# Summing eight experts through accumulating DMAs, and three-pass half-precision second products for some expert pairs

### Which function is being tuned?

```python
x = x + conv(_ln_c(x))            # gated linear mixing over 256 positions; done in the earlier part of each turn
t = x.reshape(32, 256, 64)
xf = _ln_t(t).reshape(-1, 64)     # 8192 tokens of 64 channels
gate_logits = xf @ Wg + bg
top_w, top_i = jax.lax.top_k(gate_logits, 2)
w_dense = jnp.sum(one_hot(top_i, 8) * softmax(top_w)[..., None], axis=1)
out = zeros_like(xf)
for e in range(8):                # all eight experts are computed densely
    h = gelu(xf @ W1[e] + b1[e])  # hidden width 256
    out = out + w_dense[:, e:e+1] * (h @ W2[e] + b2[e])
return t + out
```

### What was edited?

Two things are changed. The sum over experts: in groups 0 to 6 VectorE weighs experts 0 and 1 straight into two accumulators, experts 2 to 7 are added to the accumulator of even or odd experts by accumulating DMAs that GpSimd issues, and GpSimd merges the two with one add; the last group still adds on GpSimd and VectorE. The accumulators are doubled over the groups. The second products: for the pairs (group, expert) listed in `SPLIT`, 26 of the 64, the float32 product becomes three passes of half precision (high weights by high h, low weights by high h, high weights by low h). The high part of h is the upper half of each float32 word, read in place; the low part is one VectorE subtraction of 128x1024 for each of the two halves of an expert. W2 is split once on GpSimd. `POOL_UNITS` is empty, so GpSimd makes no low part. In the first turn `scale_v(3)` and `gate_weights(1)` trade places.

```diff
+SPLIT = {1: (3, 7), 2: (0, 3, 7), 3: (0, 3, 7), 4: (0, 3, 7), 5: (0, 3, 6, 7), 6: (0, 1, 3, 6, 7), 7: (0, 1, 2, 3, 4, 5)}
+POOL_UNITS = {}
+LOW_BUFS = 4
...
+        w2_hi = sb("w2_hi", [P, UNITS, C], F16)
+        w2_lo = sb("w2_lo", [P, UNITS, C], BF16)
...
+        h_lo = [sb(f"h_lo{i}", [P, GT], BF16) for i in range(LOW_BUFS)]
...
-        acc = sb("acc", [P, HALF])
+        acc = [[sb(f"acc{i}{k}", [P, HALF]) for k in range(2)] for i in range(2)]
...
+        h_hi = [upper(t[:, :]) for t in h32]
...
+        def add_by_dma(pool, g, e):
+            pool.wait_ge(S["wy_ready"], EXPERTS * g + e + 1)
+            if e > 3 or g > 0:
+                wait_dma(pool, g, e - 2)
+            pool.dma_start(acc[g % 2][e % 2][:, :], wy[e % WBUFS][:, :], accum_op=ALU.add).then_inc(
+                S[by_dma[e % 2]], 16)
+        def merge_sums(pool, g):
+            wait_dma(pool, g, EXPERTS - 2)
+            wait_dma(pool, g, EXPERTS - 1)
+            pool.tensor_tensor(acc[g % 2][0][:, :], acc[g % 2][0][:, :], acc[g % 2][1][:, :],
+                               ALU.add).then_inc(S["sums_merged"], 1)
...
+        def low_of_h(eng, g, c, done):
+            e = c // HALVES
+            eng.wait_ge(S["h_ready"], UNITS * g + c + 1)
+            eng.wait_ge(S["mm2_done"], EXPERTS * g + e - LOW_BUFS // HALVES + 1)
+            eng.tensor_tensor(h_lo[c % LOW_BUFS][:, :], h32[c % BUFS][:, :], h_hi[c % BUFS],
+                              ALU.subtract).then_inc(S[done], 1)
...
             def turn(g):                                   # GpSimd
-                    if p >= 5:
-                        add_expert(pool, g, p - 4)
-                    if p < 4 and g > 0:
-                        add_expert(pool, g - 1, p + 4)
...
+                    if p == 7 and g == 0:
+                        split_w2()
...
+                    if p < 3 and g > 0:
+                        add_by_dma(pool, g - 1, p + 5)
+                    if p == 4 and g > 0:
+                        merge_sums(pool, g - 1)
...
+                    if p >= 5 and g < GROUPS - 1:
+                        add_by_dma(pool, g, p - 3)
+                    if p >= 4 and g == GROUPS - 1:
+                        add_expert(pool, g, p - 3)
...
             def second_product(g, e):                      # TensorE
+                if not is_split(g, e):
...
+                    return
+                pe.wait_ge(S["w2_split"], 1)
+                last = HALVES * (e + 1) - 1
+                for c in range(HALVES * e, last + 1):
+                    for w in (w2_hi, w2_lo):
+                        for k in range(2):
+                            pe.matmul(y_p[e % 2][k * C:(k + 1) * C, :], w[:, c, :],
+                                      h_hi[c % BUFS][:, k * HALF:(k + 1) * HALF],
+                                      start=(c == HALVES * e and w is w2_hi), stop=False, skip_group_check=True)
+                if lows_until(g, last, False) > 0:
+                    pe.wait_ge(S["low_by_dve"], lows_until(g, last, False))
...
+                for c in range(HALVES * e, last + 1):
                     for k in range(2):
+                        ins = pe.matmul(y_p[e % 2][k * C:(k + 1) * C, :], w2_hi[:, c, :],
+                                        h_lo[c % LOW_BUFS][:, k * HALF:(k + 1) * HALF],
+                                        start=False, stop=(c == last), skip_group_check=True)
                 ins.then_inc(S["mm2_done"], 1)
...
             def turn(g):                                   # VectorE
                         weigh(g, p - 3)
                     elif g > 0:
                         weigh(g - 1, p + 5)
+                    if p > 0:
+                        lows(g, p - 1)
+                    elif g > 0:
+                        lows(g - 1, EXPERTS - 1)
```

More of the change, by code:

```diff
@@ L40, with is_split, on_pool, lows_until @@
 HALF = GT // 2
+SPLIT = {1: (3, 7), 2: (0, 3, 7), 3: (0, 3, 7), 4: (0, 3, 7), 5: (0, 3, 6, 7), 6: (0, 1, 3, 6, 7), 7: (0, 1, 2, 3, 4, 5)}
+POOL_UNITS = {}
+LOW_BUFS = 4
+def is_split(g, e):
+    return e in SPLIT.get(g, ())
+def on_pool(g, c):
+    return c in POOL_UNITS.get(g, ())
+def lows_until(g, c, pool):
+    return sum(1 for i in range(g + 1) for n in range(UNITS if i < g else c + 1)
+               if is_split(i, n // HALVES) and on_pool(i, n) == pool)
 def build(nc, x, W_in, dt_bias, A_log, D_param, ln_gamma, ln_beta, W_out, Wg, bg, W1, b1, W2, b2, out):
@@ L183, in build @@
             idx_ready gap_ready tanh_ready gates_ready hot_ready hw_ready wd_ready
-            wdt_psum wdt_sbuf gates_stored z_psum h_ready mm2_done wy_ready acc_added
-            flipped out_ready out_done""".split()
+            wdt_psum wdt_sbuf gates_stored z_psum h_ready mm2_done wy_ready acc_added even_by_dma odd_by_dma sums_merged
+            flipped out_ready out_done w2_high w2_split low_by_dve low_by_pool""".split()
         S = {n: sem(n) for n in names}
@@ L271, in copied, with wait_dma @@
             return IMAGES * (g - 1) + b
-        def added(g, e):
-            return (EXPERTS - 1) * g + e
+        by_dma = ("even_by_dma", "odd_by_dma")
+        def wait_dma(eng, g, e):
+            eng.wait_ge(S[by_dma[e % 2]], 16 * (3 * g + e // 2))
+        def add_by_dma(pool, g, e):
[9 more added lines that the diff above has]
+                               ALU.add).then_inc(S["sums_merged"], 1)
         def add_expert(eng, g, e):
             eng.wait_ge(S["wy_ready"], EXPERTS * g + e + 1)
[L280 to L287, removed]
+            if e > 1:
+                eng.wait_ge(S["acc_added"], e - 1)
+            eng.tensor_tensor(acc[g % 2][0][:, :], acc[g % 2][0][:, :], wy[e % WBUFS][:, :],
+                              ALU.add).then_inc(S["acc_added"], 1)
+        def low_of_h(eng, g, c, done):
[4 more added lines that the diff above has]
+                              ALU.subtract).then_inc(S[done], 1)
         N_CONV, N_FFN = 16 * 7, 16 * 4
@@ L437, in fill, with split_w2, lows @@
                 scales_in(3)
+            def split_w2():
+                pool.wait_ge(ffn_loaded, N_FFN)
+                pool.tensor_copy(w2_hi[:, :, :], w2_s[:, :, :]).then_inc(S["w2_high"], 1)
+                pool.wait_ge(S["w2_high"], 1)
+                pool.tensor_tensor(w2_lo[:, :, :], w2_s[:, :, :], w2_hi[:, :, :],
+                                   ALU.subtract).then_inc(S["w2_split"], 1)
+            def lows(g, e):
+                for c in range(HALVES * e, HALVES * (e + 1)):
+                    if is_split(g, e) and on_pool(g, c):
+                        low_of_h(pool, g, c, "low_by_pool")
             def turn(g):
@@ L459, in turn @@
                 if g == GROUPS - 1:
-                    for e in range(4, EXPERTS - LATE):
+                    for e in range(5, EXPERTS - LATE):
                         add_expert(pool, g, e)
@@ L890, in second_product @@
                     pe.wait_ge(S["o_copied"], copied(FILL_Y, 0))
-                for c in range(HALVES * e, HALVES * (e + 1)):
+                if not is_split(g, e):
+                    for c in range(HALVES * e, HALVES * (e + 1)):
+                        for k in range(2):
+                            ins = pe.matmul(y_p[e % 2][k * C:(k + 1) * C, :], w2_s[:, c, :],
+                                            h32[c % BUFS][:, k * HALF:(k + 1) * HALF],
+                                            start=(c == HALVES * e), stop=(c == HALVES * e + 1),
+                                            skip_group_check=True)
+                    ins.then_inc(S["mm2_done"], 1)
+                    return
[3 more added lines that the diff above has]
+                    for w in (w2_hi, w2_lo):
+                        for k in range(2):
+                            pe.matmul(y_p[e % 2][k * C:(k + 1) * C, :], w[:, c, :],
[3 more added lines that the diff above has]
+                    pe.wait_ge(S["low_by_dve"], lows_until(g, last, False))
+                if lows_until(g, last, True) > 0:
+                    pe.wait_ge(S["low_by_pool"], lows_until(g, last, True))
+                for c in range(HALVES * e, last + 1):
                     for k in range(2):
[L893 to L896, removed]
+                        ins = pe.matmul(y_p[e % 2][k * C:(k + 1) * C, :], w2_hi[:, c, :],
+                                        h_lo[c % LOW_BUFS][:, k * HALF:(k + 1) * HALF],
+                                        start=False, stop=(c == last), skip_group_check=True)
                 ins.then_inc(S["mm2_done"], 1)
@@ L921, in flip_sum @@
             def flip_sum(g):
-                pe.wait_ge(S["acc_added"], added(g, EXPERTS - 1))
+                pe.wait_ge(S["sums_merged"], g + 1)
                 if g < GROUPS - 2:
@@ L928, in flip_sum @@
                 for q in range(TILES // 2):
-                    ins = pe.transpose(sum_p[:, q * P:(q + 1) * P], acc[:, q * P:(q + 1) * P], ident[:, :])
+                    ins = pe.transpose(sum_p[:, q * P:(q + 1) * P], acc[g % 2][0][:, q * P:(q + 1) * P], ident[:, :])
```

(29 more changed lines are left out.)

### Where does the old version spend its time?

The page is one execution under the profiler, slowest core; times in us unless marked ns, Lnnn a source line. Parts: engine busy times, 40 slices in busy tenths (PEclk is TensorE's granted clock), DMA queues, the critical chain, the costliest instruction groups (busy, mean ns, idle before and its releaser), DMA issues.

```text
span 312.3 us, 6681 instructions
## 1 busy us (share of the span) xinstructions
PE 288.9 (92%) x2307; PEld 127.9 (41%) x2307; DVE 224.9 (72%) x720; ACT 213.5 (68%) x418; POOL 151.4 (48%) x125
## 2 busy tenths in 40 slices
PE   2987978999799999999999999999999999999995
PEld 2876843543243344343444334343434323323232
DVE  4997894799558896989699896787767465922135
ACT  1454597697479776977788777976667676556650
POOL 5242425737650498409970798137802681433061
PEclk9999799999799999999999999999999999999999
DMA  3990001820173127101630146012720173127111
GB/s 86 212 189 8 3 0 34 192 52 0 29 176 73 36 61 181 35 2 49 164 98 3 38 118 128 28 35 48 164 65 16 42 172 79 35 60 181 37 34 34
DMA packets 48065, 23.38 MB, mean 75 GB/s; under 512 B 6928, under 2 KB 47520, under 8 KB 48032
## 3 DMA queue, kind: packets, MB, share of 16 engines
q1 hardware_dynamic: 47152, 22.92, 30.9%
q10 hardware_dynamic: 880, 0.05, 0.2%
HBM read 20.59 MB, written 2.36 MB: 73 GB/s over the span
## 4 chain that ended last, share of the span: by engine, by line
PE 58%; DVE 8%; ACT 7%; issue 6%; POOL 2%; DVEq 0%; ACTq 0%; POOLq 0%
PE bank L893 28%; PE bank L879 20%; ACT h L609 4%; PE bank L848 2%; ACT L539 2%; PE bank L782 2%; DVE hw L1357 1%; DVE wd L1360 1%; PE bank L808 1%; PE bank L864 1%; PE bank L908 1%; PE bank L816 1%; ACT L543 1%; PE bank L929 1%; POOL rstd L408 1%
## 5 line engine op out<-in xcount | busy, mean ns | idle before, releaser
L609 ACT ACTIVATE h<-bank,b_c 128x1024 f32<-128x1024 f32 x128 | 136.2, 1113 | 40.3 <-PE bank L879 39.5
L893 PE MATMUL bank<-h,w_s 128*64 128x512 f32 x504 | 123.3, 611 | 0.0
L1370 DVE SCALAR_TENSOR_TENSOR wy<-bank,b_c,gb 128x512 f32<-128x512 f32 x63 | 46.8, 746 | 48.3 <-PE bank L893 48.2
L879 PE MATMUL bank<-xt,w_hi 64*128 64x512 f16 x512 | 76.9, 379 | 1.0 <-ACT h L609 0.7
L287 POOL TENSOR_TENSOR acc<-acc,wy 128x512 f32<-128x512 f32 x46 | 65.2, 1417 | 14.6 <-DVE wy L1370 12.0
L893 PEld LDWEIGHTS bank<-h,w_s 128*64 128x64 f32 x504 | 30.9, 137 | 52.4 <-issue 50.3
L287 POOL TENSOR_TENSOR acc<-wy 128x512 f32<-128x512 f32 x8 | 10.1, 1268 | 84.5 <-PE bank L929 83.0
L879 PE MATMUL bank<-xt,w_lo 64*128 64x512 f16 x256 | 48.6, 376 | 0.0
L879 PEld LDWEIGHTS bank<-xt,w_hi 64*128 64x128 f16 x512 | 19.4, 94 | 42.2 <-ACT h L609 18.7
L1097 DVE BATCH_NORM_STATS2 st<-x 128x6 f32<-128x64 f32 x128 | 17.7, 212 | 16.9 <-POOL x L424 13.2
L387 POOL TENSOR_TENSOR rstd<-veps,neg_half 128x8 f32<-128x8 f32 x8 | 14.2, 1773 | 23.1 <-DVE veps L1111 22.0
(11 more groups left out here) (138 smaller groups left out, 420.2 us busy)
## 6 DMA issues: line engine op xcount, KB each, us to landing
gb<-gates_dram SPq DMA_DIRECT2D x128, 128.0 KB, 4.8
out_dram<-out_s SPq DMA_DIRECT2D x7, 256.0 KB, 2.3
w<-in_L_ffn_W_dram SPq DMA_DIRECT2D x2, 512.0 KB, 6.0
x<-in_x_dram SPq DMA_DIRECT2D x2, 256.0 KB, 3.1
x<-in_x_dram SPq DMA_DIRECT2D x1, 512.0 KB, 3.9
w_s<-in_L_ffn_W_dram SPq DMA_DIRECT2D x1, 512.0 KB, 7.8
gates_dram<-wdt SPq DMA_DIRECT2D x8, 32.0 KB, 1.8
out_dram<-out_s SPq DMA_DIRECT2D x2, 128.0 KB, 1.8
```

The lines of the kernel that those rows point to most:

```text
L609: act.activation(h32[c % BUFS][:, :], z_p[c % 2][:, :], ACT.Gelu, bias=b1_c[:, c:c + 1], scale=1.0 / WSCALE).then_inc(S["h_ready"], 1)
L879: ins = pe.matmul(z_p[c % 2][:, k * HALF:(k + 1) * HALF], w[rows, c * P:(c + 1) * P], xt[g % 2][rows, part * HALF:(part + 1) * HALF], star ...
L893: ins = pe.matmul(y_p[e % 2][k * C:(k + 1) * C, :], w2_s[:, c, :], h32[c % BUFS][:, k * HALF:(k + 1) * HALF], start=(c == HALVES * e), sto ...
L1370: dve.scalar_tensor_tensor(out=wy[e % WBUFS][:, :], in0=y_p[e % 2], scalar=b2_c[:, e:e + 1], in1=gb[e][:, :], op0=ALU.add, op1=ALU.mult).t ...
```

### What were the times without the change?

| | before |
|---|---|
| median of 3 runs | 315.44 us (315.16 to 315.48) |
| the profiled execution, and its span | 314.11 us, 312.3 us |
| busy: PE / DVE / ACT / POOL | 288.9 (92%) / 224.9 (72%) / 213.5 (68%) / 151.4 (48%) us |
| PE L893, second products, float32, x504 | 123.3 us busy |
| PE L879, first products, three passes, x512 and x256 | 76.9 + 48.6 us busy |
| DVE L1370, weighing, 128x512, x63 | 46.8 us, mean 746 ns |
| POOL L287, adding into acc, 128x512, x46 | 65.2 us, mean 1417 ns |
| DMA, share of 16 engines (q1) | 30.9% |

### Did it help?

Run time went down by 2.5%.

The kernel after the change takes 307.24 us (median of 4 runs, 306.54 to 307.49) against 315.3 us for the kernel before (median of 4 runs, 314.31 to 315.48): a ratio of 0.9747, 95% interval 0.9721 to 0.9774. The profiled execution took 306.54 us with a span of 304.7 us.

The account below looks back on a forecast made before the run. TensorE was taken to bound the turns, with VectorE becoming the bound in turns 2 to 5. Gains of 2 us (turns 1 to 5), 2 (gates) and 3 (last eleven pairs) gave 7 us: 308.5 us, range 303 to 315.

Parts of the forecast that it names:

- turns 1 to 5: Turns 1 to 5 together: 2 us gained; turns 2 to 5 gain 0 to 0.8 us each.
- The last eleven pairs: Last turns, VectorE busy 5.86 of 23 us: up to 5.2 us less what subtractions hold back, summed as 3 us.
- VectorE as the bound of the middle turns: Turns 2 to 5: VectorE about 32.5 us against TensorE's 31.6 us, so VectorE bounds; gain 0 to 0.8 us each.
- What a split pair gives TensorE: Each split second product takes 1.40 us instead of 1.87, saving 0.47 us; 26 pairs give 12.2 us at most.
- The gates of the later turns: Turn 6: the gate chain, where one 128x64 product took 1.29 us, loses about 2 us.
- The way to slower: Subtractions near 1.86 us, DMA issue delays VectorE; turns 2 to 5 grow 2 us each: 319 us; slower 0.21.

### Why was the prediction right in its time and wrong in its parts?

The measured time, 307.24 us against 315.3 us, lay near the forecast of 308.5 us and in its range of 303 to 315 us. The parts of the sum did not all hold, and that they added up so well was in part luck: with the two swapped calls put back the changed kernel took 310.65 us against 314.95 us, a gain of 4.3 us where the parts that the forecast did name were to give 7.

**The main cause.** About half of the 8.1 us comes from two calls that changed places. In the first turn VectorE made the gates of group 1 only after a scaling and a subtraction of 128x1024. TensorE waited 2.00 us for them, the granted clock of the next stretch fell (0.73 from 79 to 82 us and 0.56 from 82 to 84 us, so part of it ran at 1.2 GHz and not at 2.4), and one second product took 3.38 us instead of 1.87. The wait and the slow product together are 3.5 us. With the gates first the kernel before alone took 311.0 us against 315.05 us, ratio 0.9871; with the old order put back the kernel after took 310.65 us instead of 307.24 us. The other half comes from the DMA sums and the splits together: from 311.0 us with the order alone to 307.24 us. The traces divide it: from the first transpose of a sum to the last transpose, the order alone takes 203.77 us, as the kernel before does, the DMA sums without splits 201.14 us, and both 199.65 us. That is 2.6 us for the sums and 1.5 us for the splits.

**The step that failed.** The forecast was "2 us from turns 1 to 5, 2 from the gates and 3 from the last eleven pairs". It has no term for the order of the gates in the first turn, although the diff shows it and the chain of waits in the trace of the kernel before has the product of 3.38 us. That term was worth 3.4 to 4.1 us. What hid the miss is that the named parts gave less than their share. In the middle turns, from the transpose of the first sum to that of the fourth the kernel after takes 102.45 us and the kernel before 101.54 us, a loss of 0.9 us where a small gain was forecast.

**The last eleven pairs: too large.** Forecast were 3 us. Three of the eleven lie in a stretch that the splits left as long as it was (28.89 and 28.85 us); the other eight took the two that follow it from 38.31 to 37.19 us, so all eleven gave about 1.1 us. The forecast read VectorE's room from a window near the end, where it is busy 5.86 of 23 us. One stretch earlier, where the first three of them fall, it is busy 18.39 of 29.62 us in the kernel before, and five pairs filled it to 25.55 of 28.85 us:

```profile
239.17:268.79 29.62, 28.96 (x199) 9.91 (x197) 18.39 (x60) 19.72 (x30) 14.80 (x11) 1.00 0.34 82
```

**VectorE as the bound of the middle turns: right, their size not.** Four turns were to gain 0 to 0.8 us each; the first three lost 0.9 us together, the fourth gained 2.0. Forecast were 32.5 us of VectorE's work in a turn, with some 3 us given back by GpSimd. In a stretch of 34 us VectorE's same instructions took 29.17 us with the adds on GpSimd and 25.35 us with the sums on DMAs: 3.8 us back. With three split pairs it was busy 33.06 us, and TensorE fell from 33.75 to 32.17 us. With these nine pairs left out the kernel took 306.2 us, no slower than with them.

**What a split pair gives TensorE: right within a tenth.** A first product and a float32 second product took 1.40 + 1.87 = 3.27 us. In the last turn of the kernel after, the starts of the first products lie 2.86 us apart. This is TensorE's timeline there (start us, length; several passes of one line together):

```profile
279.78 0.60 PE L945 MATMUL bank<-xt,w_hi 64*128 64x512 f16 x4
...
281.18 0.42 PE L971 MATMUL bank<-h,w_hi 128*64 128x512 bf16 x2
...
282.11 0.60 PE L980 MATMUL bank<-h_lo,w_hi 128*64 128x512 bf16 x4
282.64 0.60 PE L945 MATMUL bank<-xt,w_hi 64*128 64x512 f16 x4
```

The split second product lasts from 281.18 to 282.64, 1.46 us instead of the 1.40 us forecast, and a pair gives 0.41 us instead of 0.47. All 26 pairs would give 10.7 us. Against the kernel with DMA sums and no split they gave 2.7 us by the medians (309.96 to 307.24), of which the traces show 1.5 us behind the first transpose of a sum. The rest lies ahead of it, where one pair is split and where the granted clock differed between the two traces before any split.

**Where the rest of those 10.7 us went: TensorE waits for VectorE.** Behind the middle turns, the kernel after against the same kernel with no pair split, stretch by stretch: three pairs took a stretch from 31.54 to 30.30 us, which is the full 1.24 us; five pairs took the next from 28.89 to 28.85 us; six took one from 26.97 to 24.85 us (2.1 of 2.5 us); the last two made the end longer, 11.34 to 12.34 us, counted from the transpose of the seventh sum to the first of the end. These last two are best added up: without the nine pairs of the middle turns, and with the same splits here, they took 26.64 and 10.52 us, where the kernel after took 24.85 and 12.34 us. In the stretch where five pairs gave nothing, TensorE is idle for 1.68 us, and its timeline names the waits:

```profile
255.03 0.62 PE L980 MATMUL bank<-h_lo,w_hi 128*64 128x512 bf16 x4 [1.06 <-DVE h_lo L328]
257.55 0.62 PE L930 MATMUL bank<-ident,xs 128*128 128x128 f16 x8 [0.49 <-DVE xs L1363]
```

At the end GpSimd still adds the experts itself. VectorE and GpSimd in the kernel after, there:

```profile
284.83 1.22 DVE L328 TENSOR_TENSOR h_lo<-h 128x1024 bf16<-128x1024 f32 x1
285.97 0.74 DVE L1470 SCALAR_TENSOR_TENSOR wy<-bank,b_c,gb 128x512 f32<-128x512 f32 x1
286.63 3.85 DVE L328 TENSOR_TENSOR h_lo<-h 128x1024 bf16<-128x1024 f32 x2
287.14 6.71 POOL L320 TENSOR_TENSOR acc<-acc,wy 128x512 f32<-128x512 f32 x3
290.40 0.74 DVE L1470 SCALAR_TENSOR_TENSOR wy<-bank,b_c,gb 128x512 f32<-128x512 f32 x1
291.06 3.88 DVE L328 TENSOR_TENSOR h_lo<-h 128x1024 bf16<-128x1024 f32 x2
```

Two subtractions take 3.85 and 3.88 us beside the three adds, where two of them took 2.35 us from 268.22 us on, beside nothing but the issue of a DMA. TensorE then waits 0.70 us for `h_lo` at 295 us. That the adding holds the subtractions up at the end, and what this costs, was read from the trace and not tried in a run.

**The gates of the later turns: right in kind, spread wider than forecast.** Forecast were 2 us, in turn 6. In the kernel before, the two operations L1357 and L1360 on 128x64 took 1.29 and 1.23 us there beside two of GpSimd's adds, and TensorE waited 1.10 us for them. With the DMA sums and no split they took 0.23 us each. L1360 in the kernel before, and the same operation with the DMA sums and no split:

```profile
272.53 1.23 DVE L1360 TENSOR_TENSOR wd<-hw 128x64 f32<-128x64 f32 x1
```

```profile
268.13 0.23 DVE L1444 TENSOR_TENSOR wd<-hw 128x64 f32<-128x64 f32 x1
```

The stretch of turn 6 became 1.2 us shorter, and the two ahead of it, with the gates of turns 4 and 5, 0.7 us each: 2.6 us together.

**The way to slower: the danger was real, the condition not met.** It was forecast that issuing DMAs might hold VectorE up, and that subtractions might run near 1.86 us. They took 1.46 us in the mean, 1.22 in the median and 2.31 at most. With the adds on GpSimd and the splits the kernel took 327.38 us, ratio 1.0392. So with the new order in all four, the time was 311.0 us with neither part, 310.0 us with the DMA sums, 327.4 us with the splits and 307.2 us with both. By these times the DMA sums are worth 1 us by themselves (2.6 us in the traces) and 20 us under the splits.

The Trainium skill, "SBUF — State Buffer", section "SBUF: two separate sides", says that VectorE and GpSimd share one pair of ports, that an operation of VectorE with two inputs in SBUF and a GpSimd operation that reads SBUF exclude each other, and that the later one waits for the whole of the other. The traces agree: the subtraction took 1.22 us alone and up to 2.31 us beside an add, while the weighing, which reads PSUM and one tile of SBUF, took 743 to 749 ns in every kernel here.

### What carries over to other kernels?

Read a diff for its reordered lines as well, and look in the chain for the wait that ends at each of them: here a swap gave as much as both rewrites together, since the idle time was followed by a lower clock, and both went with the swap. Before work is moved from the bound engine to another, add the new work to the other's busy time, one turn at a time. Where VectorE was busy 29 of 34 us, the subtractions made the three middle stretches 12 us longer; where it was busy 25 of 34 us, they just fitted and gained nothing; only later turns with more room paid, and those not all. Moving adds off GpSimd is worth as much as the room it makes on VectorE, which is nothing until something needs it.

### What did the runs show of the hardware?

- What GpSimd costs a VectorE operation goes by the length of GpSimd's operation: one of 128x64 took 1.29 us beside an add and 0.23 us without it. A single v_lo of 128x1024 took 3.47 us in the kernel after, beside two GpSimd operations of 1.47 and 1.43 us, and ended 1.1 us after the second of them.

```profile
143.54 1.47 POOL L434 TENSOR_TENSOR us<-u,us 128x512 f16<-128x512 f32 x1
143.86 3.47 DVE L1340 TENSOR_TENSOR v_lo<-v 128x1024 f16<-128x1024 f32 x1
144.80 1.43 POOL L442 TENSOR_TENSOR x<-x,bw 128x512 f32<-128x512 f32 x1
```

- Issuing an accumulating DMA kept GpSimd for 0.85 to 1.20 us (median 0.90), but did not hold VectorE up: the twelve subtractions of the kernel after that ran beside an issue, and beside nothing else on GpSimd, took 1.21 to 1.22 us each, as alone. Two of them, and the issue:

```profile
268.22 2.35 DVE L328 TENSOR_TENSOR h_lo<-h 128x1024 bf16<-128x1024 f32 x2
```

```profile
268.61 0.85 POOL L305 DMA_DIRECT2D acc<-wy  x1 [1.39 <-DVE wy L1470]
```

- An accumulating DMA of 256 KB from SBUF to SBUF landed 4.5 us after its issue in the median, 3.3 to 8.0 us. By the Trainium skill, "DMA: Bandwidth & Descriptors", section "Anatomy of one DMA — SWDGE (gpsimd) path", a DMA issued there takes about 2.0 us and its bytes at 436 GB/s, an estimate of 2.6 us; the measured 4.5 us decides. Three in a row for each of two sums still fitted into a turn of some 30 us.

- The granted clock can differ between executions of the same instructions. Between 38 and 40 us it was 1.00 in the kernel after and 0.50 in the kernel without nine later pairs, and the first gates came 1.1 us later. In the later dip, near 80 us, both traces with the old order have it, behind single waits of 2.00 and 2.70 us. With the splits, GpSimd's adds and the new order, waits of 0.90 and 1.38 us at 77 and 80 us were followed by none.
